# Message and pair gathers of a graph layer: five row slots for the pairs, nine message groups in the sums, groups over two steps, a flat read-back

### What does this kernel compute?

```python
x_i, x_j = x[dst], x[src]
key   = (x_i @ Wk + bk).reshape(-1, H, DH)
msg   = (x_j @ Wm + bm).reshape(-1, H, DH)
query = (x_j @ Wq + bq).reshape(-1, H, DH) / sqrt(DH)
scores = sum(query * key, axis=2)
smax  = segment_max(scores, src, N);  e = exp(scores - smax[src])
alpha = e / segment_sum(e, src, N)[src]
alpha = alpha * segment_sum(ones, src, N)[src][:, None]
out = segment_sum((msg * alpha[:, :, None]).reshape(-1, D), dst, N)
h = out @ W1 + b1
h = relu((h - mean(h)) * rsqrt(var(h) + BN_EPS) * gamma + beta)   # over all nodes
return layernorm(x + h @ W2 + b2, axis=-1)
```

### What does the change do?

The pairs take five row slots in turn instead of two, so a block waits for the block five before it to be turned. `look_up` splits the seven look-ups of a query block into three behind its turn and four behind its product; they stood ahead of the turn before. EARLY goes from 15 to 14 and SHADE from 20 to 19, so nine message groups instead of eight are made during the sums, in other steps; each spans two steps, with its product behind the next step's `first_layer`. More of their gathers are issued ahead of the alpha scatter (12, before 4) and ahead of the first product into `ended` (37 in all, before 28). SENT goes from 24 to 23, so two scatters fewer and two one-hot tiles more. `alpha_d` is read back in contiguous pieces into `gs` instead of strided into `sc`, and the sum that follows writes `sc`.

```diff
-EARLY = 15
+EARLY = 14
-SHADE = 20
-EXTRA = {3: 20, 6: 21, 9: 22, 12: 23, 15: 24, 18: 25, 21: 26, 24: 27}
+SHADE = 19
+EXTRA = {2: 19, 4: 20, 6: 21, 8: 22, 11: 23, 14: 24, 17: 25, 20: 26, 23: 27}
-MID_SOFTMAX, BEHIND_WEIGHTS, AHEAD_OF_ENDS = 4, 10, 28
+MID_SOFTMAX, BEHIND_WEIGHTS, AHEAD_OF_ENDS = 12, 18, 37
-SENT = 24
+SENT = 23
...
-        p_in = [sem(f"p_in{h}") for h in range(2)]
+        p_in = [sem(f"p_in{h}") for h in range(5)]
...
-        free_slots = [2 + (EARLY + i) % 3 for i in range(3)] + [0, 1]
+        pair_slots = [0, 1] + [2 + (EARLY + i) % 3 for i in range(3)]
+        free_slots = [pair_slots[(BLOCKS + i) % 5] for i in range(5)]
...
             sp.wait_ge(a_out, 16 * 2 * SENT)
+            sp.wait_ge(spread_made, len(placed))
             for n in range(4):
-                sp.dma_start(whole[:, n * U:(n + 1) * U, 0:U * H],
-                             alpha_d.rearrange("(p g t) h -> p g (t h)", p=P, t=U)[:, n * U:(n + 1) * U, :])\
+                sp.dma_start(gs[:, n * U * U * H:(n + 1) * U * U * H],
+                             alpha_d.rearrange("(p t) h -> p (t h)", p=P)[:, n * U * U * H:(n + 1) * U * U * H])\
...
-                if g >= EARLY and slot_of(g) < 2:
-                    pool.wait_ge(p_turned, BLOCKS)
+                if EARLY <= g < EARLY + 5:
+                    pool.wait_ge(p_turned, BLOCKS - 4 + g - EARLY)
...
                 for k in range(BLOCKS):
-                    if k >= 2:
-                        pool.wait_ge(p_turned, k - 1)
                     n = k - PG
+                    if 2 <= k < 5:
+                        pool.wait_ge(m_turned, EARLY - 4 + k)
+                    if k >= 5:
+                        pool.wait_ge(p_turned, k - 4)
                     if is_query(k):
-                        fetch(k % 2, pair_i[:, 0, :], k * U, p_in[k % 2])
+                        fetch(pair_slots[k % 5], pair_i[:, 0, :], k * U, p_in[k % 5])
...
             for g in range(GROUPS - 2):
                 if g == 1:
                     keep_weights(3)
-                if g in EXTRA:
-                    extra_turned(EXTRA[g], g)
                 square(g)
-                if g in EXTRA:
-                    extra_made(EXTRA[g], g)
+                if g - 1 in EXTRA:
+                    extra_made(EXTRA[g - 1], g)
...
             def add_laid(n):
-                dve.tensor_tensor(v, v, laid.rearrange(...)[:, n * U:(n + 1) * U],
+                sent = gs[:, n * U * U * H:(n + 1) * U * U * H].rearrange("p (g t h) -> p g t h", t=U, h=H)
+                dve.tensor_tensor(v, sent, laid.rearrange(...)[:, n * U:(n + 1) * U],
...
+                def look_up(first, past):
+                    for u in range(first, past):
+                        find(u)
+                        if u + 2 < UNITS:
+                            tell(u + 2)
...
                 for k in range(BLOCKS):
                     p = k % 2
-                    if is_query(k):
-                        for u in range(k * U, (k + 1) * U):
-                            find(u)
-                            if u + 2 < UNITS:
-                                tell(u + 2)
-                    pe.wait_ge(p_in[p], 16 * U * (k // 2 + 1))
+                    pe.wait_ge(p_in[k % 5], 16 * U * (k // 5 + 1))
...
-                    flip(pair_ps(k)[0], rows[:, p, :]).then_inc(p_turned, 1)
+                    flip(pair_ps(k)[0], rows[:, pair_slots[k % 5], :]).then_inc(p_turned, 1)
+                    if is_query(k):
+                        look_up(k * U, k * U + 3)
...
                     wide(pair_ps(k)[1], wq if is_query(k) else wk, ringA[:, p, :]).then_inc(p_made, 1)
+                    if is_query(k):
+                        look_up(k * U + 3, (k + 1) * U)
...
             def first_layer(g):
                 if g - 1 in EXTRA:
-                    pe.wait_ge(m_kept, EXTRA[g - 1] + 1)
+                    pe.wait_ge(mx_kept, EXTRA[g - 1] + 1)
+                if g - 2 in EXTRA:
+                    pe.wait_ge(m_kept, EXTRA[g - 2] + 1)
...
                     if i + 2 < GROUPS:
                         expand(i + 2)
-                    if i - 1 in EXTRA:
-                        extra_wide(EXTRA[i - 1], i - 1)
                     if i == 2:
                         pe.wait_ge(at_kept, 4)
                     first_layer(i)
+                    if i - 1 in EXTRA:
+                        extra_wide(EXTRA[i - 1], i)
```

More of the change, by code:

```diff
@@ L618, in _ @@
                 for k in range(BLOCKS):
-                    if k >= 2:
-                        pool.wait_ge(p_turned, k - 1)
                     n = k - PG
+                    if 2 <= k < 5:
+                        pool.wait_ge(m_turned, EARLY - 4 + k)
+                    if k >= 5:
+                        pool.wait_ge(p_turned, k - 4)
                     if is_query(k):
-                        fetch(k % 2, pair_i[:, 0, :], k * U, p_in[k % 2])
+                        fetch(pair_slots[k % 5], pair_i[:, 0, :], k * U, p_in[k % 5])
                     else:
                         pool.wait_ge(keys_set, n + 1)
-                        fetch(k % 2, pair_i[:, 1 + n % 2, :], (n // 2) * U, p_in[k % 2])
+                        fetch(pair_slots[k % 5], pair_i[:, 1 + n % 2, :], (n // 2) * U, p_in[k % 5])
                 step.skip(SORT)
@@ L785, in square @@
                 if g < BLANK:
+                    if g in EXTRA:
+                        extra_turned(EXTRA[g], g)
                     act.wait_ge(h_kept, g + 1)
@@ L1532, in add_laid @@
                 v = whole[:, n * U:(n + 1) * U, 0:U * H].rearrange("p g (t h) -> p g t h", h=H)
-                dve.tensor_tensor(v, v, laid.rearrange("p (h g t) -> p g t h", h=H, t=U)[:, n * U:(n + 1) * U],
+                sent = gs[:, n * U * U * H:(n + 1) * U * U * H].rearrange("p (g t h) -> p g t h", t=U, h=H)
+                dve.tensor_tensor(v, sent, laid.rearrange("p (h g t) -> p g t h", h=H, t=U)[:, n * U:(n + 1) * U],
                                   ALU.add).then_inc(laid_added, 1)
@@ L1968, in extra_wide @@
                 pe.wait_ge(mx_kept, g + 1)
+                kept_h(pe, at)
                 wide(PS[2 * (1 - at % 2) + 1], wm, ringA[:, 0, :]).then_inc(m_made, 1)
```

### Where does the old version spend its time?

The page is one execution under the profiler, slowest core; times in us unless marked ns, Lnnn a source line. Parts: engine busy times, 40 slices in busy tenths (PEclk is TensorE's granted clock), DMA queues, the critical chain, the costliest instruction groups (busy, mean ns, idle before and its releaser), DMA issues. The chain is left out here.

```text
span 830.9 us, 9105 instructions
## 1 busy us (share of the span) xinstructions
PE 579.0 (70%) x2350; PEld 349.3 (42%) x2350; DVE 601.4 (72%) x1963; ACT 290.0 (35%) x532; POOL 600.8 (72%) x681
## 2 busy tenths in 40 slices
PE   1555555467667777758994778776887887878873
PEld 1232223244445555524442344434645454545641
DVE  5999998676721111487994988874599999999877
ACT  0112211101111000122001346664567676766634
POOL 7777777745677777777777779973777777777770
PEclk9996555678976655567997989998999999999786
DMA  2545444411111222358302547632599999999945
GB/s 62 172 142 176 149 137 137 140 30 42 45 51 52 54 53 49 95 180 307 113 2 41 159 127 204 191 131 103 178 342 394 367 387 363 377 379 383 373 183 196
DMA packets 47770, 146.77 MB, mean 177 GB/s; under 512 B 17023, under 2 KB 25036, under 8 KB 47708
## 3 DMA queue, kind: packets, MB, share of 16 engines
q1 hardware_dynamic: 22776, 71.74, 25.3%
q10 hardware_dynamic: 7172, 44.14, 13.1%
q0 software_dynamic: 17760, 30.20, 13.1%
HBM read 84.96 MB, written 64.24 MB: 180 GB/s over the span
## 5 line engine op out<-in xcount | busy, mean ns | idle before, releaser
L583 POOL DMA_INDIRECT rows<-in_x,src_i x196 | 193.0, 985 | 58.9 <-issue 55.8
L705 POOL DMA_INDIRECT z_d<-big,out_i x182 | 178.9, 983 | 64.4 <-issue 54.0
L583 POOL DMA_INDIRECT rows<-in_x,pair_i x126 | 120.5, 956 | 58.3 <-issue 38.4
L1719 PE MATMUL ps<-ident,rows 128*128 128x128 f32 x322 | 63.9, 359 | 65.1 <-DMA rows<-in_x,src_i 40.5
L1719 PEld LDWEIGHTS ps<-ident,rows 128*128 128x128 f32 x322 | 50.7, 186 | 98.2 <-DMA rows<-in_x,src_i 54.8
L855 ACT ACTIVATE room<-room,lnsm 128x128 f32<-128x128 f32 x208 | 82.4, 481 | 2.2 <-DVE lnsm L1684 2.2
L768 ACT ACTIVATE ringA<-ps 128x896 f32<-128x896 f32 x18 | 16.5, 916 | 141.8 <-PE ps L1719 141.8
L1651 DVE BATCH_NORM_STATS2 lnst<-room 128x6 f32<-128x128 f32 x322 | 64.6, 278 | 0.8
L1714 PE MATMUL ps<-ringA,wm 128*128 128x512 f32 x56 | 48.6, 963 | 21.4 <-ACT ringA L728 17.2
L2026 PE MATMUL ps<-w,ringA 128*128 128x128 f32 x378 | 60.5, 309 | 0.0
L1676 DVE TENSOR_TENSOR room<-room,ps 128x512 f32<-128x512 f32 (+1 forms) x92 | 51.0, 613 | 12.8 <-PE ps L2039 12.8
(11 more groups left out here) (404 smaller groups left out, 1228.0 us busy)
## 6 DMA issues: line engine op xcount, KB each, us to landing
room<-in_x SPq DMA_DIRECT2D x22, 896.0 KB, 7.5
y<-room ACTq DMA_DIRECT2D x22, 896.0 KB, 6.7
z_d<-zring ACTq DMA_DIRECT2D x20, 896.0 KB
rows<-z_d SPq DMA_DIRECT2D x14, 896.0 KB, 8.9
z_d<-zring SPq DMA_DIRECT2D x8, 896.0 KB
ringB<-z_d SPq DMA_DIRECT2D x7, 896.0 KB
zring<-z_d SPq DMA_DIRECT2D x6, 896.0 KB, 12.9
room<-last_d SPq DMA_DIRECT2D x22, 224.0 KB, 3.6
```

The lines of the kernel that those rows point to most:

```text
L583: pool.indirect_dma_start(out=rows[:, slot, k * D:(k + 1) * D], out_offset=None, in_=x[:, :], in_offset=column(table, t + k)).then_inc(don ...
L705: pool.indirect_dma_start(out=z_d[:, :], out_offset=at, in_=group(big, g)[:, k * D:(k + 1) * D], in_offset=None, bounds_check=N - 1, oob_i ...
L1719: last = pe.transpose(out[:, k * P:(k + 1) * P], data[:, k * P:(k + 1) * P], ident[:, :])
```

### What were the times without the change?

| what | value |
|---|---|
| median of three runs | 834.79 us |
| the profiled execution | 832.67 us, its span 830.9 us |
| busy share of the span: PE, DVE, ACT, POOL | 70%, 72%, 35%, 72% |
| POOL, gathers by `src_i`, L583 | x196, 193.0 us busy |
| POOL, gathers by `pair_i`, L583 | x126, 120.5 us busy |
| POOL, scatters to `alpha_d`, L660 | x48, 46.8 us busy |
| mean granted clock of TensorE | 0.826 |

### What was predicted before the run?

It took POOL (GpSimd) to set the time up to the weights' scatter and to share the bound with TensorE in the sums; 18 + 1 + 4.5, about 23.5 us, gave 811 us, between 803 and 822.

### What happened to the run time?

Change in run time: -3.1%.

The changed kernel takes 810.44 us (median of four runs, 808.7 to 812.43); the kernel before, with the runs made beside it, 837.14 us (831.53 to 840.57). The ratio is 0.9688, with a 95% interval of 0.9624 to 0.9752: faster, inside the predicted range and less than 1 us from the predicted time. The kernel before has medians from 833.3 to 837.1 us in the sets of runs of this document, so 2 or 3 us between runs of different sets are not told apart. The profiled execution took 812.43 us, its span is 810.7 us, and the mean granted clock is 0.826 as before.

The account below looks back on a forecast made before the run.

Parts of the forecast that it names:

- The bound: From the first gather to the weights' scatter: POOL (GpSimd) sets the time, issuing one gather each 1.25 us.
- The slots: Pair list: with five row slots and the turn ahead of the look-ups, six waits on TensorE go, worth 18 us.
- The late indices: Start of the pair list: POOL arrives near 141.5 us, query indices are cast at 143.16; about 2 us lost.
- The cover in the softmax: Ahead of the weights' scatter: 12 gathers instead of four cover the weights' coming forward by some 26 us.
- The flat read-back: Weights read back after the last scatter: contiguous reading, part of a 7.77 us wait, may give 1 us.
- The sums: Sums stage, where POOL shares the bound with TensorE: 2.5 us and perhaps 2 more, 4.5 us expected.
- two gathers fewer: Sums stage: POOL issues two gathers less there, giving 2.5 us.
- the shorter hold of the first layer: Sums stage: the first layer is held up for less time, giving perhaps 2 us.
- The dense stage: Dense stage: keeps its length, no gain or loss.
- The other side: Sums: groups over two steps break TensorE's flow, clock 0.95 to 0.62; about 833 us, no gain (within 1%: 0.07).

### Why was the prediction right, and where a step of it missed?

The main cause of the gain is the six waits of GpSimd in its list of 126 pair gathers, 19.9 us in the profile before and none after. GpSimd issues gathers and scatters one after the other, with no other idle time above 2.2 us from the first gather to the weights' scatter before the change, and sets when the sums can start, so what its list loses there the kernel loses. With two slots and the late turn put back together, and all else of the change kept, the kernel took 829.6 us, and the kernel before 833.3 beside it; the whole change took 810.4. The pair part is therefore worth about 19 us (20 against five slots alone, 809.3 us in the same set of runs) and the rest about 4.

- **The bound.** The prediction held that GpSimd sets the time up to the weights' scatter. Right: where the waits came back (21.0 us) the time rose by 19 us, and GpSimd issued the last scatter at 443.4 us instead of 426.5.
- **The slots.** It said that five slots together with the turn ahead of the look-ups take the six waits away, worth 18 us. The size is right, the pairing is more than was needed: with five slots alone the kernel took 809.3 us, with the early turn alone 816.2 us. It did not separate the two. The early turn alone leaves one real wait, 4.7 us, because TensorE is busy elsewhere until 167.7 us, whatever the number of slots. Not foreseen at all was the idle time of 2.1 us ahead of the 114th pair gather, which the three kernels with two slots have and those with five do not; it adds 1.8 us to what the slots gave.
- **The late indices.** It allowed about 2 us for GpSimd's arriving ahead of the query indices. This term was mis-sized: the wait was 5.25 us in the profiled execution, and 4.0 to 5.2 in the five kernels made from the changed one. The cast of the indices is not the end of it: the first gather follows 2 us later, and the cast itself came at 143.2 to 144.4 us in those, at 147.0 in this one, whose start was 2.8 us late. What it added up for the last scatter (18 us of waits and 1.3 of one issue, less 2) gives 17.3, which it called some 18. The scatter came 13.3 us earlier in this profile with its late start, and 16.2 to 17.5 in the three kernels that kept five slots with one other part taken out.
- **The cover in the softmax.** Twelve gathers instead of four ahead of the weights' scatter were to fill GpSimd's list, as the weights would come forward by more than the scatter: by some 26 us, it said, though its terms (18 and 8.75, less 2) give 24.75. They came forward by 23.3 us (355.2 against 378.5), and from there 11 gathers were still issued ahead of the scatter. The bound stayed GpSimd's list.
- **The flat read-back.** It was to give 1 us. The data came earlier: the first sum starts 4.5 us behind the start of the last scatter instead of 7.6. But nothing of that is seen at the end: with the read-back strided again, the kernel took 808.8 us. GpSimd's splits of the weights stand behind six gathers and decide when the first layer starts, so VectorE waited 3.3 us there instead; its first work on that layer begins 19.4 us behind the last scatter with the flat read-back and 19.6 with the strided one. The Trainium skill's page DMA: Bandwidth & Descriptors (section Specifications) gives 512 B as the least transfer for full rate. The traces, which show the landing and no rate, agree in direction: between the changed kernel with the strided and with the flat read-back, packets under 512 B fall from 16,959 to 13,375 and the median landing from 3.6 to 2.3 us. It changes a wait that does not set the end.
- **The sums.** It forecast 4.5 us, 2.5 from two gathers fewer and 2 from the shorter hold of the first layer. The stage gave 5.1 us (123.9 to 118.8), but not so divided: with each group made in one step again the profile shows 1.0 us more, which is no more than kernels with the same sums differ by (118.7 to 120.6), and the time none (809.4 us). The step "the shorter hold of the first layer" is the one that missed; while it has gathers left in the loop, GpSimd waits for almost nothing, and its list sets the pace. By the rows, 1.2 of the 5.1 us stand ahead of GpSimd's first product of the sums, where an idle time of 2.96 us fell to 0.45 and one more gather took 1.25; the other 3.9 stand behind it, and two gathers fewer are 2.5 of these by their issue time. So of gathers the whole stretch is only one shorter, 1.25 us and not 2.5, and the shorter idle time makes up for it. Which part of the change shortened that idle time was not tested; with the read-back strided again it is 1.33 us.
- **The dense stage.** It was to keep its length. From the end of the last scan it is 267.1 us in the profile before and 264.8 to 265.7 in all six later ones. No run explains these 2 us.
- **The other side.** It feared that groups over two steps would let TensorE's granted clock fall from 0.95 to 0.62 in the sums and take back the gain. The clock there is 0.95 before and after.

So the total came out less than 1 us off, and in part this is luck, as misses cancel: the indices took some 3 us more than allowed, and of the two small gains on the side, the flat read-back and the shorter hold, nothing is seen; the idle time at the 114th gather, the shorter wait ahead of the sums' first product and the unchanged stage gave 1.2 to 1.8 us each that the sum did not hold. The closeness is also one of the time and less of the gain: 23.5 us were forecast from 834.8, and beside runs of 837.1 it was 26.7.

The Trainium skill's page Perfetto Trace Analysis (section Identifying Performance Opportunities) says that the same gap, repeated on an engine that should be saturated, can mean that there is no room for the next tile. The trace before has such a row of gaps, 1.7, 1.7 and 1.6 us. More slots did close them; but so did an earlier release of the same two slots, without any memory.

### What carries over to other kernels?

When a producer waits for a slot, ask first when the slot is released: moving the release ahead of work that does not need it took away 13 of 19 us here, and more slots all of it. A ring need not match a slow consumer for good; it has to hold the lag until the consumer catches up, here up to five blocks at 10 to 13 us against 8.75. A ring that is just long enough shows no wait either: here the margin was 0.2 us. And a transfer that lands sooner is worth nothing when the next use stands behind other issues in a busy engine's list: look for who ends the wait one step further on.

### What was not expected of the hardware?

From the cast of the indices to the first gather that uses them it took 2 us in the changed kernel (147.01 to 148.98), although the engine was idle; it is 2.0 us in the five kernels made from it as well. A register load and a branch stand there in the program; in the kernel before, where the indices came 7 us ahead of GpSimd, the same place shows 0.30 us of idle time. One gather of the pair list takes 2.5 us to issue instead of 0.94, in every kernel that ran: the first of the list before, the fifth in the changed one (the longest in the gather line, 2,472 and 2,501 ns). And ahead of the 114th gather of that list GpSimd stood idle for 2.1 us in the three kernels with two slots and for the usual 0.30 in the four with five, with no other engine to end it. No run tells why.
